# Four reorderings around the second layer's attentions of a two-layer decoder: a tail step moved behind the mixture's end, a ScalarE copy behind a group of exponentials, a TensorE score ahead of a projection

## The chip, the cores and the metric

The kernel runs on one core of one Trainium2 chip. The metric is the device time of one execution in microseconds (us); smaller is better. Engines that matter here: TensorE (matmuls; the profile lists its weight loads apart as PEld and its matmuls as PE), VectorE (DVE), ScalarE (ACT), GpSimd (POOL) and SyncE (SP), which issues the transfers. Each engine works through its own list of instructions in order, and they wait for each other on semaphores.

## The reference, cut to what matters

Two decoder layers over x of 32 sequences x 128 tokens x 128 features. Layer 0 (a recurrence, two attentions with a feed-forward part, a mixture of experts) ends with the mixture. Then come the two parts that the change touches, and a second mixture:

```python
x = _layernorm(x + mixture(x))                      # layer 0's end
# layer 1: self-attention, 16 heads of 8, rotary positions
scores = einsum('bhqd,bhkd->bhqk', rope(q), rope(k)) / sqrt(8)
out = softmax(scores) @ v
x = _layernorm(x + out @ Wo + bo)
# layer 1: cross-attention on ctx, no softmax: silu, with masked scores giving 0
scores = where(mask == 0, -1e9, einsum('bhqd,bhkd->bhqk', q, k) * SCALE)
x = _layernorm(x + (silu(scores) @ v) @ Wo.T)
```

## The kernel before

All of x stays on the chip as X[token, sequence, feature]. Every stage is a list of steps written out by hand for each engine; the order in the text is the order on the engine. Semaphores count finished pieces: `need(eng, s, n)` and `eng.wait_ge(s, n)` stop an engine until s has reached n.

**The mixture of layer 0** (tail0_pe, tail0_act, tail0_dve, tail0_pool) goes over n = 0..7 blocks of four sequences and 8 experts each. On VectorE, `acc(k)` adds an expert's output (line 1496 is its operation), `measure` takes the statistics of a finished block (lines 1228 and 1231), GpSimd's `root` makes 1/sqrt of the variance (lines 1243 and 1245, a power), and VectorE's `finish(n)` writes the normalised block into X (line 1237). The first steps of the self-attention are called from inside this tail as `next_step(t)`.

**The self-attention of layer 1** (attn1_pe, attn1_act, attn1_dve, attn1_pool) has one step per sequence t. TensorE: `score(t)` (line 1679, four matmuls in four groups of 32 rows, into banks 0 to 3), `turn(t-1, 3)` (four transposes, line 1690), `output(t-1)` (lines 1711 and 1716), `project(t+2)` (line 1671), `tokens(t)` (one transpose of X for sequence t+3 into bank 7, line 1664), `turn(t, 0)`, `weigh(t-1)` (probabilities times values, line 1703, in groups of 32 columns, also into bank 7), `turn(t, 1)`, `turn(t, 2)`. The weighing waits until ScalarE has copied the transposed tokens out of the same bank:

```python
pe.wait_ge(l1.xT_sb, min(b + 4, B - 1) + 1)
```

ScalarE: `exps(t, g)` for g = 0..3 (line 1745, four exponentials each), `turned(t, g)` (line 1752, copies the transposed probabilities out of the two ring banks 4 and 5), `tokens(t)` (line 1757, the copy that the weighing waits for). VectorE: `greatest` (line 1811, the maxima that exps needs), values, residual, statistics, rope, heads, turned (line 1817). GpSimd: `keys` (lines 1887 and 1889), `biased`, `inv`.

**The cross-attention of layer 1** (attnx_pe, attnx_act, attnx_dve, attnx_pool) has one step per sequence as well. TensorE: `weigh(t-1)` (line 2001), routing logits (line 1947), `project(t+2)` (lines 1971 and 1972), a routing transpose (line 1941), `turn(t+3)` (line 1963), `output(t-1)` (line 2009), `key(t+2)` (line 1980), `score(t+1)` (line 1989). ScalarE: four silu (line 2042), heads (line 2048), turned (line 2053), a copy (line 1952), keys (line 2036). VectorE: four masks (line 2095), `residual` (line 2101, reads the bank of `output`, with the statistics of lines 2103 and 2105), `values` (line 2082), `queries` (line 2087, 128x512). `project` and the logits share a bank with values and queries, so they wait for the last query expansion; `weigh(b)` waits for the masks of b and for ScalarE's keys of b+2; `score(b)` waits for the silu of b-1.

Of the kernel before, what the change touches and what calls it, by code (L numbers as in the profile page):

```python
# [11 lines left out]
B, T, D = 32, 128, 128  # L12
NB = 4
NIT = B // NB
# [26 lines left out]
def build(nc, ins, out):  # L41
    ctx = ExitStack()
    with ctx:
# [85 lines left out]
        class rk:  # L129
# [5 lines left out]
            exps = sem("rk_exps")  # L135
# [83 lines left out]
        class l1:  # L219
# [5 lines left out]
            turned = sem("l1_turned")  # L225
# [1240 lines left out]
        def tail0_dve(dve, next_step):  # L1466
            def residual(g):
                ff_sum_up(dve, g, bank[7])
                dve.drain()
                measure(dve, ff_site, ff_res).then_inc(ff.stats, 1)  # L1470

            def outer(g):
                outer_sum(dve, g)
                dve.drain()
                measure(dve, sum_site, ff_sum).then_inc(ff.sum_stats, 1)

            def outer_normal(g):
                outer_scaled(dve, g)
                dve.drain()
                measure(dve, g0_site, by4(X4[:, g, :]))  # L1480
                dve.drain()
                squares(dve)

            nc.vector.memset(combine0[1], 0.0)

            def init(n):
                dve.wait_ge(m0.bias, n + 1)
                nc.vector.scalar_tensor_tensor(flat4(m0_res[n % 2]), X4[:, n, :], 2.0, bank[7][:, :],
                                               ALU.mult, ALU.add).then_inc(m0.init, 1)
                dve.drain()  # L1490

            def acc(k):
                n, e = k // E0, k % E0
                dve.wait_ge(m0.down, k + 1)
                for b in range(NB):
                    last = nc.vector.scalar_tensor_tensor(m0_res[n % 2][:, b, :], bank[4 + k % 2][:, b * D:(b + 1) * D],
                                                          combine0[n % 2][:, b, e:e + 1], m0_res[n % 2][:, b, :],
                                                          ALU.mult, ALU.add)
                last.then_inc(m0.acc, 1)
                dve.drain()  # L1500

            def finish(n):
                dve.wait_ge(m0.rstd, n + 1)
                scaled(m0_site, by4(X4[:, n, :]), m0_res[n % 2]).then_inc(m0.out, 1)

            for n in range(NIT + 1):
                first, second, now = n + 2 < NIT, 0 <= n + 1 < NIT, 0 <= n < NIT
                if n == 0:
                    ff_normal(dve, 1)
                if now:  # L1510
                    init(n)
                if n >= 1:
                    acc(n * E0 - 1)
                    measure(dve, m0_site, m0_res[(n - 1) % 2]).then_inc(m0.stats, 1)
                if n >= 1 and second:
                    route_tokens(dve, n + 1)
                if now:
                    acc(n * E0)
                if n == NIT:
                    next_step(0)  # L1520
                if n >= 1:
                    finish(n - 1)
                if n == NIT - 1:
                    l1_tables_first(dve)
                if n == 0:
                    outer(1)
                if now:
                    acc(n * E0 + 1)
                if n == 0:
                    outer_normal(1)  # L1530
                if now:
                    acc(n * E0 + 2)
                if n == 0:
                    route_tokens(dve, 1)
                if first:
                    residual(n + 2)
                if now:
                    acc(n * E0 + 3)
                if second:
                    route_logits(dve, n + 1, bank[7])  # L1540
                    route_choose(dve)
                if n == NIT - 1:
                    l1_tables_second(dve)
                if now:
                    acc(n * E0 + 4)
                if first:
                    ff_normal(dve, n + 2)
                if second:
                    route_share(dve, n + 1)
                if now:  # L1550
                    acc(n * E0 + 5)
                if n == NIT - 1:
                    next_step(-2)
                if first:
                    outer(n + 2)
                if now:
                    acc(n * E0 + 6)
                if first:
                    outer_normal(n + 2)
                if n == NIT - 1:  # L1560
                    next_step(-1)
# [11 lines left out]
        def tail0_pool(pool, next_step):  # L1573
            for n in range(-1, NIT + 1):
                first, g = n + 2 < NIT, n + 2
                if first and n >= 0:
                    ff_inputs(pool, g)
                if n == NIT:
                    next_step(-2)
                    next_step(-1)  # L1580
                if n >= 1:
                    pool.wait_ge(m0.stats, n)
                    root(pool, m0_site, m0_site.mv[:, :, 1], lneps).then_inc(m0.rstd, 1)
                if first:
                    pool.wait_ge(ff.stats, g + 1)
                    root(pool, ff_site, ff_site.mv[:, :, 1], lneps).then_inc(ff.rstd, 1)
                    ff_affine(pool, g)
                    pool.wait_ge(ff.sum_stats, g + 1)
                    root(pool, sum_site, sum_site.mv[:, :, 1], lneps).then_inc(ff.sum_rstd, 1)
                    pool.wait_ge(g0.stats, g + 1)  # L1590
                    root(pool, g0_site, g0_sq, rmseps).then_inc(g0.rstd, 1)
                pool.drain()
# [147 lines left out]
        def attn1_act(act):  # L1740
            def exps(b, g):
                act.wait_ge(l1.maxes, QUAD * b + g + 1)
                need(act, l1.probsT, QUAD * (b - 2) + g + 1)
                for h in range(QUAD):
                    last = nc.scalar.activation(l1_probs[b % 2][:, g, h, :], bank[g][:, h * T:(h + 1) * T], ACT.Exp,  # L1745
                                                bias=l1_nmax[b % 2][:, g, h:h + 1])
                last.then_inc(l1.probs, 1)

            def turned(b, g):
                act.wait_ge(l1.probsT, QUAD * b + g + 1)  # L1750
                need(act, l1.pv, b - 1)
                nc.scalar.activation(l1_probsT[b % 2][:, g, :, :].rearrange("p h t -> p (h t)"), ring1(b, g)[:, :],
                                     ACT.Copy).then_inc(l1.probsT_act, 1)

            def tokens(t):
                act.wait_ge(l1.turned, t + 4)
                nc.scalar.activation(l1_xT[(t + 3) % 3], bank[7][:, 0:T], ACT.Copy).then_inc(l1.xT_sb, 1)

            def step(t):
                now = 0 <= t < B  # L1760
                if t >= 1:
                    turned(t - 1, 3)
                if now:
                    exps(t, 0)
                if t + 3 < B:
                    tokens(t)
                if now:
                    exps(t, 1)
                    exps(t, 2)
                    turned(t, 0)  # L1770
                    exps(t, 3)
                    turned(t, 1)

            return step
# [179 lines left out]
        def attnx_pe(pe):  # L1954
# [57 lines left out]
            def step(t):  # L2012
                if t >= 1:
                    weigh(t - 1)
                if t > ROUTED_AFTER:
                    routed_logits(pe, t - ROUTED_AFTER - 1)
                if 0 <= t + 2 < B:
                    project(t + 2)
                if t >= ROUTED_AFTER:
                    routed_tokens(pe, t - ROUTED_AFTER)  # L2020
                if t + 3 < B:
                    turn(t + 3)
                if t >= 1:
                    output(t - 1)
                if 0 <= t + 2 < B:
                    key(t + 2)
                if 0 <= t + 1 < B:
                    score(t + 1)

            return step  # L2030

# [539 lines left out]
        def _(pool):  # L2571
# [34 lines left out]
            step = attn1_pool(pool)  # L2606
            tail0_pool(pool, step)
            nc.gpsimd.memset(w2_l1[0:128 - REST, :, PAIRS, :], 0.0)
            for t in range(B + 2):
                step(t)  # L2610
                if t in (20, 24):
                    lx_mask(pool, (t - 20) // 4)
# [53 lines left out]
        def _(dve):  # L2666
# [22 lines left out]
            attention_dve(dve)  # L2689
            step = attn1_dve(dve)  # L2690
            tail0_dve(dve, step)
            for t in range(1, B + 2):
                step(t)
                if t == 4:
                    lx_prepare(dve)
# [61 lines left out]
```

## Time and profile before

| what | value |
|---|---|
| median of 3 runs | 1959.65 us (1958.86 to 1960.54) |
| the profiled execution: its own time | 1960.54 us |
| the profiled execution: its span | 1958.8 us |
| TensorE matmuls busy | 1870.1 us, 95% |
| VectorE busy | 1417.7 us, 72% |
| ScalarE busy | 1214.4 us, 62% |
| GpSimd busy | 562.3 us, 29% |

The span goes from the first to the last instruction of one profiled execution; the run's own time has 1.7 us more around it. An engine's busy share is an average over stages that have different limits, so each stage has to be read by itself.

### The profile page before, as it was taken

How to read it: one execution, taken by the hardware profiler on the slowest of the kernel's cores; microseconds unless marked ns; L12 is line 12 of the kernel's file. 1: busy time of each engine (PE TensorE's matmuls, PEld its weight loads, DVE VectorE, ACT ScalarE, POOL GpSimd, SP SyncE). 2: the span in 40 equal slices, each digit the busy share in tenths (PEclk: the TensorE clock that was granted, in tenths of full speed). 3: DMA queues.
4: the chain of work that ended last, by engine and by line, in shares of the span. 5: the costliest groups of instructions: out<-in, count | busy, mean ns of one | idle time of the engine just before them, and what ended most of it. 6: DMA issues, size and time to landing. Idle time of an engine off the chain costs nothing.

```text
span 1958.8 us, 48644 instructions
## 1 busy us (share of the span) xinstructions
PE 1870.1 (95%) x17206; PEld 1498.5 (77%) x17206; DVE 1417.7 (72%) x3593; ACT 1214.4 (62%) x4022; POOL 562.3 (29%) x894
## 2 busy tenths in 40 slices
PE   7999999999999999999989999989999899899998
PEld 5888888888888888888867777767776566677775
DVE  6678788887888878767757667678888799545443
ACT  2667677676776767878644445467887677333333
POOL 2222223223222221112122212134555477211100
PEclk9999999999999999999999999999999999999999
DMA  7100000000000000000000000000000400000000
GB/s 220 46 2 2 2 2 2 2 2 2 1 2 2 2 2 1 2 2 2 2 1 1 1 1 1 1 12 2 2 3 2 131 18 3 1 1 11 12 7 17
DMA packets 30231, 25.74 MB, mean 13 GB/s; under 512 B 5277, under 2 KB 26789, under 8 KB 29993
## 3 DMA queue, kind: packets, MB, share of 16 engines
q1 hardware_dynamic: 29992, 22.62, 4.0%
q8 instruction: 142, 2.33, 0.5%
q14 instruction: 97, 0.79, 0.1%
HBM read 20.52 MB, written 2.10 MB: 12 GB/s over the span
## 4 chain that ended last, share of the span: by engine, by line
issue 43%; PE 27%; DVE 8%; POOL 8%; ACT 5%; POOLq 5%; SPq 2%; DVEq 1%; DMA 0%; PEldq 0%; PEld 0%; ACTq 0%
PE bank L1318 6%; PE bank L1310 5%; ACT wbig L1745 4%; DVE work L2095 3%; POOL work L1119 3%; PE bank L2248 2%; PE bank L2235 2%; PE bank L2237 2%; PE bank L1679 2%; SPq L2509 2%; POOLq L1122 2%; DVE work L1811 1%; POOLq L1096 1%; POOL H L1123 1%; POOL work L1097 1%
## 5 line engine op out<-in xcount | busy, mean ns | idle before, releaser
L782 ACT ACTIVATE work<-bank,work 128x128 f32<-128x128 f32 x1024 | 364.8, 406 | 195.7 <-DVE work L880 195.7
L551 PE MATMUL bank<-work,wbig 128*128 128x128 f32 x2048 | 262.4, 277 | 3.6 <-ACT work L845 3.6
L782 ACT ACTIVATION_READ_ACCUMULATOR work<-bank,work 128x1 f32 x1024 | 250.0, 244 | 0.0
L551 PEld LDWEIGHTS bank<-work,wbig 128*128 128x128 f32 x2048 | 246.2, 194 | 4.2 <-ACT work L845 3.8
L887 DVE TENSOR_TENSOR work<-work 128x512 f32<-128x512 f32 x256 | 179.0, 699 | 20.1 <-issue 1.3
L797 ACT ACTIVATE work<-bank 128x512 f32<-128x512 f32 x256 | 170.9, 668 | 28.3 <-PE bank L564 28.3
L880 DVE TENSOR_REDUCE work<-bank 128x4 f32<-128x512 f32 x256 | 159.1, 685 | 33.6 <-PE bank L590 33.6
L564 PE MATMUL bank<-ident,work 128*128 128x128 f32 x1024 | 158.0, 277 | 17.9 <-DVE work L887 17.6
L564 PEld LDWEIGHTS bank<-ident,work 128*128 128x128 f32 x1024 | 113.6, 140 | 66.7 <-issue 38.8
L1387 ACT ACTIVATE work<-bank,col_b 128x512 f32<-128x512 f32 x128 | 87.5, 689 | 107.2 <-PE bank L1310 107.0
L1117 POOL TENSOR_TENSOR work<-work,lneps 128x1 f32<-128x1 f32 x64 | 15.5, 243 | 478.9 <-DVE work L1059 478.9
L2399 DVE TENSOR_TENSOR work<-wff,bank 128x320 f32<-128x320 f32 (+1 forms) x128 | 62.5, 489 | 123.6 <-ACT wff L2318 123.1
L1745 ACT ACTIVATE wbig<-bank,work 128x128 f32<-128x128 f32 x512 | 144.7, 406 | 4.7 <-DVE work L1811 4.7
L1318 PEld LDWEIGHTS bank<-wff,work 128*128 128x128 f32 x1024 | 123.3, 191 | 24.5 <-issue 24.5
L590 PEld LDWEIGHTS bank<-work 64*128 64x128 f32 x2048 | 135.1, 188 | 4.0
L791 ACT ACTIVATE work<-bank 128x512 f32<-128x512 f32 x192 | 132.0, 688 | 5.2 <-PE bank L551 5.2
L590 PE MATMUL bank<-work 64*128 64x128 f32 x2048 | 135.0, 271 | 0.0
L557 PE MATMUL bank<-wbig,work 128*128 128x512 f32 x256 | 134.0, 606 | 0.8 <-ACT work L791 0.8
L611 PE MATMUL bank<-wbig,work 128*128 128x128 f32 x1024 | 131.3, 281 | 0.9 <-DVE work L875 0.9
L900 DVE COPY work<-bank 128x512 f32<-128x512 f32 x128 | 88.7, 693 | 54.6 <-PE bank L557 53.7
L574 PE MATMUL bank<-work 128*64 128x128 f32 x2048 | 127.8, 276 | 0.0
L574 PEld LDWEIGHTS bank<-work 128*64 128x64 f32 x2048 | 112.3, 137 | 19.1 <-issue 17.0
(344 smaller groups left out, 4093.7 us busy)
## 6 DMA issues: line engine op xcount, KB each, us to landing
wbig<-in_moe_w SPq DMA_DIRECT2D x2, 1536.0 KB, 9.9
work<-in_mask_l SPq DMA_DIRECT2D x8, 256.0 KB, 3.1
out<-X SPq DMA_DIRECT2D x8, 256.0 KB, 2.3
H<-in_moe_w SPq DMA_DIRECT2D x3, 512.0 KB, 7.4
wff<-in_moe_w SPq DMA_DIRECT2D x1, 1024.0 KB
X<-in_x SPq DMA_DIRECT2D x1, 512.0 KB, 4.1
wbig<-in_sa_wq SPq DMA_DIRECT2D x1, 512.0 KB, 3.7
wbig<-in_sa_wk SPq DMA_DIRECT2D x1, 512.0 KB, 4.6
```

The source lines that it names most:

```text
L551: last = nc.tensor.matmul(o[:, j * T:(j + 1) * T], w[:, t * 128:(t + 1) * 128], src, start=True, stop=True)
L557: nc.tensor.matmul(ring(step, place)[:], cT, wv[:, j * 512:(j + 1) * 512], start=True, stop=True)\
L564: last = nc.tensor.transpose(o[:, h * T:(h + 1) * T], at_probs[:, g, h, :], ident[:])
L574: last = nc.tensor.matmul(o[odd * DH0:(odd + 1) * DH0, t * T:(t + 1) * T], at_v[u % 2][:, head * DH0:(head + 1) * DH0], at_probsT[:, 2 * h ...
L590: last = nc.tensor.matmul(bank[2 * pair + odd][:, h * T:(h + 1) * T], at_q[u % 2][p:p + DH0, t, :], at_k[u % 2][p:p + DH0, t, :], start=Fa ...
L782: last = nc.scalar.activation(at_probs[:, g, h, :], bank[g][:, h * T:(h + 1) * T], ACT.Exp, bias=at_nmax[:, g, h:h + 1], accum_out=at_den[ ...
L791: nc.scalar.activation(dst.rearrange("p t n -> p (t n)"), ring(step, place)[:, :], ACT.Copy, scale=DH0 ** -0.5 if piece < 2 else 1.0).then ...
L797: nc.scalar.activation(at_probsT[:, g, :, :].rearrange("p h t -> p (h t)"), ring(step, place)[:, :], ACT.Copy).then_inc(at.probsT_sb, 1)
L880: nc.vector.tensor_reduce(at_nmax[:, g, :], bank[g][:, :].rearrange("p (h t) -> p h t", h=GH), AX.X, ALU.max, negate=True).then_inc(at.max ...
L887: nc.vector.tensor_tensor(at_probs[:, g, :, :], at_probs[:, g, :, :], at_recip[:, g, :].unsqueeze(2).to_broadcast([128, GH, T]), ALU.mult)\
L1318: last = nc.tensor.matmul(bank[4 + k % 2][:, b * D:(b + 1) * D], m0_h[k % 2][:, t, b * T:(b + 1) * T], w2_l0[:, k % E0, t, :], start=(t == ...
L1745: last = nc.scalar.activation(l1_probs[b % 2][:, g, h, :], bank[g][:, h * T:(h + 1) * T], ACT.Exp, bias=l1_nmax[b % 2][:, g, h:h + 1])
```

## The change

It moves calls; no instruction is added or taken away.

- VectorE no longer does `next_step(0)` inside the mixture's tail, ahead of `finish(7)`; the loop that follows the tail begins with step 0 instead of 1.
- GpSimd no longer does `next_step(-1)` ahead of the last `root`; its loop begins with step -1.
- ScalarE's step of the self-attention takes `exps(t, 1)` ahead of `tokens(t)` and `turned(t, 0)` ahead of `exps(t, 2)`.
- TensorE's step of the cross-attention takes `score(t + 1)` ahead of `output(t - 1)` and `key(t + 2)`.

```diff
@@ tail0_dve
                 if now:
                     acc(n * E0)
-                if n == NIT:
-                    next_step(0)
                 if n >= 1:
                     finish(n - 1)
@@ tail0_pool
                 if n == NIT:
                     next_step(-2)
-                    next_step(-1)
                 if n >= 1:
                     pool.wait_ge(m0.stats, n)
                     root(pool, m0_site, m0_site.mv[:, :, 1], lneps).then_inc(m0.rstd, 1)
@@ attn1_act, step
                 if now:
                     exps(t, 0)
+                    exps(t, 1)
                 if t + 3 < B:
                     tokens(t)
                 if now:
-                    exps(t, 1)
+                    turned(t, 0)
                     exps(t, 2)
-                    turned(t, 0)
                     exps(t, 3)
                     turned(t, 1)
@@ attnx_pe, step
                 if t + 3 < B:
                     turn(t + 3)
+                if 0 <= t + 1 < B:
+                    score(t + 1)
                 if t >= 1:
                     output(t - 1)
                 if 0 <= t + 2 < B:
                     key(t + 2)
-                if 0 <= t + 1 < B:
-                    score(t + 1)
@@ GpSimd's program
             nc.gpsimd.memset(w2_l1[0:128 - REST, :, PAIRS, :], 0.0)
-            for t in range(B + 2):
+            for t in range(-1, B + 2):
                 step(t)
@@ VectorE's program
-            for t in range(1, B + 2):
+            for t in range(B + 2):
                 step(t)
```

## Rows read from the trace of the kernel before

**Rows 1.** The page, part 1: busy time, share of the span and instructions.

```profile
PE 1870.1 (95%) x17206; PEld 1498.5 (77%) x17206; DVE 1417.7 (72%) x3593; ACT 1214.4 (62%) x4022; POOL 562.3 (29%) x894
```

**Rows 2.** Busy time by stretch: us, length, engines in order, PEclk, DMA share, GB/s.

```profile
1296.00:1298.00 2.00, 1.64 (x8) 1.25 (x12) 0.51 (x1) 1.74 (x6) 1.46 (x3) 0.55 0.00 0
...
1334.00:1336.00 2.00, 2.00 (x47) 2.00 (x42) 1.23 (x5) 2.00 (x9) 1.37 (x3) 0.50 0.03 8
...
1400.00:1500.00 100.00, 93.53 (x1397) 71.77 (x1397) 85.17 (x206) 81.20 (x275) 54.73 (x85) 1.00 0.01 2
1560.00:1660.00 100.00, 93.05 (x1296) 66.34 (x1296) 96.04 (x216) 75.34 (x192) 75.53 (x78) 1.00 0.04 11
```

**Rows 3.** Timeline at the hand-over: start, duration, engine, line, operation, tiles, [idle before <-releaser].

```profile
1291.51 1.26 DVE L1811 TENSOR_REDUCE work<-bank 128x4 f32<-128x512 f32 x2
...
1292.02 1.02 POOL L1245 TENSOR_TENSOR work<-work,half 128x4 f32<-128x4 f32 x1
...
1297.39 2.09 PE L1679 MATMUL bank<-wbig,work 32*128 32x512 f32 x8
...
1298.10 1.11 DVE L1237 TENSOR_SCALAR X<-work 128x128 f32<-128x128 f32 x4
...
1299.54 1.29 DVE L1811 TENSOR_REDUCE work<-bank 128x4 f32<-128x512 f32 x2 [0.34 <-PE bank L1679]
```

**Rows 4.** Timeline of one step of the self-attention.

```profile
1403.86 0.34 PEld L1679 LDWEIGHTS bank<-wbig,work 32*128 32x128 f32 x8 [0.51 <-issue]
...
1406.15 1.14 ACT L1745 ACTIVATE wbig<-bank,work 128x128 f32<-128x128 f32 x4
...
1407.21 0.28 ACT L1757 ACTIVATE work<-bank 128x128 f32<-128x128 f32 x1
1407.34 0.42 PEld L1690 LDWEIGHTS bank<-ident,wbig 128*128 128x128 f32 x4 [0.35 <-ACT wbig L1745]
...
1407.38 2.17 ACT L1745 ACTIVATE wbig<-bank,work 128x128 f32<-128x128 f32 x8
1407.92 0.82 PEld L1703 LDWEIGHTS bank<-work 128*32 128x32 f32 x32 [0.17 <-issue]
...
1409.82 0.86 PEld L1690 LDWEIGHTS bank<-ident,wbig 128*128 128x128 f32 x8 [0.20 <-ACT wbig L1745]
...
1409.86 1.22 ACT L1745 ACTIVATE wbig<-bank,work 128x128 f32<-128x128 f32 x4
...
1411.19 0.34 PEld L1679 LDWEIGHTS bank<-wbig,work 32*128 32x128 f32 x8 [0.51 <-issue]
```

**Rows 5.** Timeline of one step of the cross-attention.

```profile
1604.22 0.28 DVE L2101 TENSOR_TENSOR work<-bank,X 128x128 f32<-128x128 f32 x1
...
1605.26 0.74 DVE L2087 SCALAR_TENSOR_TENSOR work<-bank,col_l1x_bq,work 128x512 f32<-128x512 f32 x1
...
1606.07 0.30 PEld L1947 LDWEIGHTS bank<-gate,wff 128*128 128x128 f32 x2 [0.57 <-issue]
...
1607.18 0.30 PEld L2009 LDWEIGHTS bank<-wsmall,work 128*128 128x128 f32 x2
...
1607.40 0.30 PEld L1980 LDWEIGHTS bank<-work,wsmall 128*128 128x128 f32 x2
...
1607.82 0.31 PEld L1989 LDWEIGHTS bank<-work 32*128 32x128 f32 x8
...
1608.33 0.28 DVE L2101 TENSOR_TENSOR work<-bank,X 128x128 f32<-128x128 f32 x1
...
1608.89 0.82 PEld L2001 LDWEIGHTS bank<-work 128*32 128x32 f32 x32 [0.76 <-DVE work L2095]
```

**Rows 6.** Timeline: a projection with nothing ahead of it, and VectorE's answer.

```profile
1533.40 0.49 PE L1711 MATMUL bank<-wsmall,work 128*128 128x128 f32 x2 [0.96 <-DVE work L1834]
...
1533.93 0.29 DVE L1848 TENSOR_TENSOR work<-bank,work 128x128 f32<-128x128 f32 x1 [0.58 <-PE bank L1711]
```

**Rows 7.** Line 1989, the cross-attention's scores: min/median/max ns, first and last start.

```profile
L1989 PEld LDWEIGHTS bank<-work x256: 181/182/184, 1537.0 to 1666.2; 32*128 32x128 f32 x128
```

## The prediction, made before the changed kernel was run

> **What bounds the kernel now.** I read the page's busy shares first [rows 1]: TensorE is busy for 95% of the span. That does not say that TensorE sets the pace in the places that the change touches, so I cut the span by stage. The diff touches three stretches: the hand-over from the mixture of experts to the second layer's self-attention (near 1290 us), that self-attention (32 steps), and the masked cross-attention behind it (32 steps). In the stage table [rows 2] see that the two stages differ: in the self-attention TensorE is busy for 93.5 of 100 us, VectorE for 85 and ScalarE for 81; in the cross-attention VectorE leads with 96.
>
> Then the timeline of one step each. Self-attention [rows 4]: a score starts at 1403.86 and the next at 1411.19, 7.33 us a step. The last group of exponentials starts at 1409.86 and ends 1.22 later at 1411.08, and the next score follows 0.11 behind it: the score waits for ScalarE. TensorE had loaded its last transpose by 1410.68 (1409.82 + 0.86). So ScalarE's queue paces this stage, and TensorE has only a little slack: going into another tile shape costs 0.17 (transposes' loads end at 1407.76, the weighing's begin at 1407.92), so the score could have begun at 1410.85. Slack: 1411.19 - 1410.85 = 0.34.
>
> Cross-attention [rows 5]: VectorE's residual sum comes at 1604.22 and again at 1608.33, and the rows show no idle time ahead of it. The output projection that it reads is loaded at 1607.18 and takes two matmuls, 0.49 when nothing is prefetched [rows 6], so it is there by 1607.67: 0.66 early. VectorE is in front, and TensorE waits for it: the routing logits of line 1947 start at 1606.07, 0.07 after the query expansion ends (1605.26 + 0.74 = 1606.00), with 0.57 of idle ahead of them. The scores start at 1537.0 first and at 1666.2 last, 31 intervals [rows 7]: 129.2 / 31 = 4.17 us a step.
>
> **Edit 1, VectorE's and GpSimd's step 0 and -1 taken out of the mixture's tail.** Nothing is removed; VectorE's step 0 now stands behind finish(7), GpSimd's step -1 behind root(...) and the memset. finish(7) waits for GpSimd's power, which ends at 1292.02 + 1.02 = 1293.04, and takes 1.11 (1298.10). So the first maximum moves from 1291.51 to 1293.04 + 0.05 + 1.11 = 1294.20: 2.7 later [rows 3]. Before, finish(7) stood in a gap: it ended at 1299.21, and the next maximum came only at 1299.54, with the score. Nothing is won back by its leaving. Behind the maximum are the exponentials, the transposes and score 1, all of which move by 2.7. GpSimd's keys(1) now starts behind the power's end at 1293.04 and the memset, while score 1, which reads it, moves from 1297.39 to about 1300: 7 us later, cost nothing, covered by the exponentials of step 0. TensorE's clock: it was already down to 0.55 at 1296 to 1298, after TensorE had little to do, and that score took 2.09, where one at full clock holds TensorE for 1.07 to 1.14 [rows 2, 3, 5]. TensorE now waits 2.7 longer ahead of it, so the low clock comes again and may last on: between 0 and 0.95 (once more such a score), I take 0.5. Together 3.2.
>
> **Edit 2, ScalarE's step of the self-attention.** The copy tokens(t) (line 1757, 0.28) moves behind the second group of exponentials, turned(t, 0) ahead of the third. The same instructions stand ahead of the last exponential as before, so ScalarE's sum up to it is unchanged. But weigh(t-1) on TensorE waits for that copy (xT_sb, in weigh). Now the copy starts at 1407.21 and ends at 1407.49, while the weighing starts at 1407.92: covered by the transposes of line 1690. A group of exponentials takes 1.00 (eight of them 2.17: 0.25 apart) [rows 4]. So the copy ends at 1408.49; with 0.18 for the three semaphore waits in between (the shortest such answer is 0.05, exponential to transpose) the weighing starts at 1408.67, 0.75 late. Queued behind it: turn(t, 1), turn(t, 2), then score(t+1). They have 0.34 of slack, so the score is 0.41 late, and ScalarE waits for it at its next step: the loop closes with 7.74 us. Nobody is served by the earlier turned(t, 0): turn(t, 2), which needs its ring bank, comes after the weighing anyway. tokens exists for t up to 28 and the weighing from t = 1: 28 steps x 0.41 = 11.5. Lower bound: without the 0.20 of tile change ahead of the score the slack is 0.54: 28 x 0.21 = 5.9.
>
> **Edit 3, TensorE's step of the cross-attention.** score(t+1) moves ahead of output(t-1) and key(t+2). VectorE's residual(t-1) waits for the output projection. The new loop [rows 5, 6]: query expansion ends, 0; logits 0.07; the output's old load at 1607.18, so 1.18; plus 0.20 for the change to four row groups (score's load begins 0.12 behind key's, while full loads overlap by 0.08: 1607.18 + 0.30 against 1607.40), 1.38; the score holds TensorE for 1.07 (1607.82 to 1608.89), 2.45; the output's matmuls to VectorE's start 0.53 (1533.40 to 1533.93), 2.98; residual, statistics, values and query expansion 1.78 (1604.22 to 1606.00). Sum 4.76 against 4.17: 0.59 a step. VectorE idles, and behind its residual wait statistics, values, queries and the next masks. The scores' earlier start serves nobody: the masks stand behind queries. A second loop goes over ScalarE: key(t+2) is later too, ScalarE's keys copy stands ahead of its silu, and weigh waits for k_sb. Logits to logits that way: 1.11 + 0.20 + 1.07 + 0.22 (output) + 0.53 + 0.28 (a copy of that size, as tokens' [rows 4]) + 0.10 (two answers of 0.05) + 0.99 (weighing 0.82 and the change back 0.17) = 4.50: shorter, so not binding, but it holds most of the loss up if a term above is too large. 30 steps have both score and output: 30 x 0.59 = 17.7. In the two steps ahead of them the keys copy is 1.07 late each with no VectorE work to cover it: between 0 and 2.1, I take 2. Together 19.7.
>
> At a change of tile shape the rows show 0.17 (transposes to weighing), 0.20 (weighing to transposes) and 0.20 (key to score) [rows 4, 5]. The Trainium skill, page "TensorEngine Tiling (Array Packing)", section "Tiling Modes", says that going from one tiling mode to another drains TensorE. By that rule the cross-attention gets a fourth change per step (128 to row groups, back, to column groups, back) where it had three; if the change were free the loop would be 4.56 instead of 4.76. The trace agrees, with 0.17, 0.20 and 0.20 at three such places.
>
> **Sum.** 3.2 + 11.5 + 19.7 = 34.4. The profiled execution took 1960.54 (span 1958.8 and 1.7 around it): 1994.9; the median of the runs is 0.9 below it: **1994.0 us**, 1.75% slower.
>
> **The rivals.**
> - The tile changes cost nothing at their new places (hidden under the drain of the matmuls): 2.7 + 5.9 + 30 x 0.39 = 20.3, so 1980. For it: only three places show the gap. Against: each of these shows it.
> - TensorE's clock falls in the steps themselves. At 1334 to 1336, after one late VectorE step, it stood at 0.50 [rows 2]. TensorE now idles 0.4 to 0.6 more a step. A weighing at half clock would add about its own 1.9 (1407.92 to 1409.82 [rows 4]); in 8 steps 15: 2009. Against: TensorE still is busy for over 85% of a step. The Trainium skill, page "TensorE: Matmul & The Clock Gate", section "Why this matters for your kernels", warns of idle gaps between bursts of matmuls; by it the longest new gap, at 1291 to 1295, is the one that would cost, and that is in the sum already.
> - Faster: the cross-attention is really TensorE's, and the score moved ahead fills its wait of 0.57. A step of 4.17 - 0.57 - 0.05 = 3.55 saves 18.6 in 30 steps, against 14.7 lost elsewhere: 1955.8, just past the edge. It decides only if all of TensorE's wait goes; VectorE, busy for 96 of 100 us, leaves at most 0.17 a step.
> - The change does nothing: both stages' pacing engines absorb the shift, only the hand-over's 2.7 is left: 1962.4. It needs a slack over 0.75 on TensorE in the self-attention and one over 1.27 ahead of the residual sum; the rows show 0.34 and 0.66.
>
> **How the numbers follow.** Forecast 0.77 (its own range 1988 to 2001), free tile changes 0.08, clock 0.08, faster 0.04, nothing 0.03. The measurement can tell 0.2%, 3.9 us, from no change. The range goes from the free tile changes to part of the clock case, 1980 to 2006. Faster 0.04, same 0.03, slower 0.93.
>
> **What the changed profile would show.** First maximum of the self-attention near 1294.2 instead of 1291.5, ahead of it VectorE's wait for GpSimd. Score to score 7.74 us for t = 1 to 28 and at most 7.33 behind, TensorE waiting for ScalarE's line of tokens ahead of the weighing, none ahead of the score. In the cross-attention 4.76 us a step, VectorE waiting about 0.6 for the output projection in each, VectorE's busy share down to some 84%. Wrong, if TensorE's matmuls of the output are there before the masks end, or if the copy's delay is hidden under the transposes.

## The result, and the profile of the changed kernel

| | before | after |
|---|---|---|
| median of 4 runs, us | 1959.62 (1958.86 to 1960.54) | 1993.70 (1992.31 to 1995.60) |
| ratio, 95% interval | | 1.0174 [1.0161, 1.0188] |
| profiled execution: time, span, us | 1960.54, 1958.8 | 1992.70, 1991.0 |

The change costs 34.1 us between the medians; 34.4 was forecast. Line numbers of the code behind the hand-over are three lower than in the kernel before (the score of the self-attention is L1676, that of the cross-attention L1986).

Where the 32.2 us between the two profiled spans lie, read from the starts of the scores. Each stage is cut into its beginning and its steady part:

| stretch, us | before | after | difference |
|---|---|---|---|
| start to self-attention's score 0 | 1288.94 | 1287.41 | -1.5 |
| score 0 to score 2 | 16.75 | 21.18 | +4.4 |
| score 2 to score 31 | 215.30 | 226.45 | +11.15 |
| last score to cross-attention's score 0 | 15.98 | 15.74 | -0.2 |
| cross-attention, score 0 to score 3 | 12.43 | 17.07 | +4.6 |
| score 3 to score 31 | 116.72 | 132.55 | +15.8 |
| last score to the end | 292.67 | 290.54 | -2.1 |

The first and the last line do not belong to the change: score 0 starts between 1287.3 and 1290.6 in the profiles of this study, whatever the kernel, and the last line is told below.

The page's part 1 answers to [rows 1]; TensorE and VectorE do 9 and 4 us more of busy time in 32 us more of span:

```profile
PE 1879.4 (94%) x17206; PEld 1501.0 (75%) x17206; DVE 1421.4 (71%) x3593; ACT 1213.6 (61%) x4022; POOL 563.3 (28%) x894
```

Busy time by stretch, columns as in [rows 2]: the hand-over, the middle of the self-attention, the beginning and the middle of the cross-attention.

```profile
1294.00:1296.00 2.00, 0.90 (x4) 0.71 (x5) 2.00 (x5) 1.72 (x7) 0.54 (x1) 0.56 0.00 0
1296.00:1298.00 2.00, 1.62 (x7) 0.90 (x5) 1.27 (x5) 1.99 (x8) 0.65 (x1) 0.50 0.00 0
1298.00:1304.00 6.00, 5.69 (x24) 3.82 (x25) 2.96 (x6) 3.17 (x11) 1.52 (x3) 0.50 0.00 0
...
1420.00:1520.00 100.00, 89.18 (x1312) 68.07 (x1311) 81.11 (x196) 77.37 (x260) 51.59 (x81) 1.00 0.01 2
1557.00:1564.00 7.00, 6.45 (x53) 4.00 (x49) 3.55 (x7) 3.08 (x7) 0.00 (x0) 0.51 1.09 342
1580.00:1680.00 100.00, 86.79 (x1137) 58.95 (x1130) 86.15 (x189) 65.83 (x169) 69.53 (x67) 1.00 0.04 10
```

See three things. In the two middles every engine is less busy than before and the granted clock is full (1.00): the steps have grown by waiting. VectorE's share in the cross-attention has gone from 96 to 86 of 100. And at both beginnings the clock stands at its lower level (0.50: 1.2 of 2.4 GHz): from 1294.2 on for 10.2 us (3.4 us before), and for 6.8 us at 1557.1, where it did not fall before.

The hand-over, timeline; it answers to [rows 3]:

```profile
1290.48 1.02 POOL L1245 TENSOR_TENSOR work<-work,half 128x4 f32<-128x4 f32 x1
1291.54 2.11 DVE L1237 TENSOR_SCALAR X<-work 128x128 f32<-128x128 f32 x4 [1.47 <-POOL work L1245]
1291.64 0.94 POOL L2605 MEMSET H<- 64x1024 f32 x1
1292.55 0.75 POOL L1884 TENSOR_TENSOR work<-wbig 128x256 f32<-128x256 f32 x1
1293.44 1.09 POOL L1886 TENSOR_TENSOR wbig<-work 128x512 f32<-128x512 f32 x1
1293.57 1.28 DVE L1808 TENSOR_REDUCE work<-bank 128x4 f32<-128x512 f32 x2
1295.09 0.18 PEld L1661 LDWEIGHTS bank<-ident,X 128*128 128x128 f32 x1 [5.42 <-DVE wbig L1838]
```

VectorE waits 1.47 for GpSimd's power, runs finish(7), and only then takes the first maximum: at 1293.57, which is 6.16 behind score 0 (1287.41), where it was 2.57 (1291.51 - 1288.94). TensorE sits idle for 5.42. But finish(7), the four operations of L1237, took 2.11 and not 1.11. GpSimd was at work beside it from 1291.64 on, with the memset and then keys(1).

A step of the self-attention, timeline; it answers to [rows 4]:

```profile
1428.21 0.31 PEld L1676 LDWEIGHTS bank<-wbig,work 32*128 32x128 f32 x8 [0.17 <-issue]
...
1430.47 2.16 ACT L1742 ACTIVATE wbig<-bank,work 128x128 f32<-128x128 f32 x8
1431.66 0.42 PEld L1687 LDWEIGHTS bank<-ident,wbig 128*128 128x128 f32 x4 [0.20 <-ACT wbig L1742]
1432.47 0.34 ACT L1754 ACTIVATE work<-bank 128x128 f32<-128x128 f32 x1
1432.98 0.85 PEld L1700 LDWEIGHTS bank<-work 128*32 128x32 f32 x32 [0.90 <-issue]
...
1434.91 0.86 PEld L1687 LDWEIGHTS bank<-ident,wbig 128*128 128x128 f32 x8 [0.20 <-issue]
1435.93 0.31 PEld L1676 LDWEIGHTS bank<-wbig,work 32*128 32x128 f32 x8 [0.17 <-issue]
```

Score to score is 1435.93 - 1428.21 = 7.72, and so is the median of the 31 intervals. The weighing (L1700) has 0.90 of idle ahead of it, where it had 0.17: the transposes' loads end at 1432.08, the copy of the tokens ends at 1432.81, and the weighing follows. Ahead of the score there is now only the change of tile shape, 0.17; it no longer waits for ScalarE.

A step of the cross-attention, timeline; it answers to [rows 5]:

```profile
1634.44 0.31 PEld L1986 LDWEIGHTS bank<-work 32*128 32x128 f32 x8 [0.17 <-issue]
1635.51 0.30 PEld L2006 LDWEIGHTS bank<-wsmall,work 128*128 128x128 f32 x2 [0.76 <-issue]
1636.04 0.29 DVE L2098 TENSOR_TENSOR work<-bank,X 128x128 f32<-128x128 f32 x1 [0.57 <-PE bank L2006]
1636.26 0.37 ACT L2033 ACTIVATE work<-bank,col_l1x_bk 128x128 f32<-128x128 f32 x1 [1.05 <-PE bank L1977]
1636.74 0.85 PEld L1998 LDWEIGHTS bank<-work 128*32 128x32 f32 x32 [0.71 <-issue]
1637.09 0.74 DVE L2084 SCALAR_TENSOR_TENSOR work<-bank,col_l1x_bq,work 128x512 f32<-128x512 f32 x1
1637.91 0.30 PEld L1944 LDWEIGHTS bank<-gate,wff 128*128 128x128 f32 x2 [0.32 <-issue]
1639.21 0.31 PEld L1986 LDWEIGHTS bank<-work 32*128 32x128 f32 x8 [0.17 <-issue]
```

Score to score is 4.77. The output projection (L2006) is loaded 1.07 behind the score's load, and VectorE's residual sum waits 0.57 for it. Line 2098 by itself, what its engine waited for (us, times), says that this is so in nearly every step, and where the scores lie (line 1986, min/median/max ns, first and last start):

```profile
  PE bank L2006: 16.9, 28
...
L1986 PEld LDWEIGHTS bank<-work x256: 181/184/333, 1550.8 to 1700.6; 32*128 32x128 f32 x128
```

149.6 in 31 intervals, against [rows 7]'s 129.2.

### The profile page after: what moved, and what is told of

Its sections match the earlier page's. It is cut to its first block, busy times and chain, and to the rows that moved or that the text cites. A ratio compares the mean times of both kernels' runs of the same rounds, so it can differ in the third digit from the quotient of the medians.

```text
span 1991.0 us, 48644 instructions
## 1 busy us (share of the span) xinstructions
PE 1879.4 (94%) x17206; PEld 1501.0 (75%) x17206; DVE 1421.4 (71%) x3593; ACT 1213.6 (61%) x4022; POOL 563.3 (28%) x894
## 4 chain that ended last, share of the span: by engine, by line
issue 61%; POOL 17%; POOLq 10%; PE 10%; SPq 2%; DMA 0%; DVE 0%; ACT 0%; DVEq 0%; ACTq 0%
POOL X L2132 3%; POOL work L1119 3%; PE bank L2245 2%; PE bank L2232 2%; PE bank L2234 2%; SPq L2506 2%; POOLq L1122 2%; POOL wbig L1886 2%; POOLq L1096 1%; POOL H L1123 1%; POOL work L1245 1%; POOL X L1896 1%; POOL work L1097 1%; POOLq L1885 1%; POOLq L2131 1%
## 5 line engine op out<-in xcount | busy, mean ns | idle before, releaser
L797 ACT ACTIVATE work<-bank 128x512 f32<-128x512 f32 x256 | 168.6, 659 | 29.6 <-PE bank L564 29.6
L791 ACT ACTIVATE work<-bank 128x512 f32<-128x512 f32 x192 | 129.6, 675 | 4.5 <-PE bank L551 4.5
```

Source lines behind the costliest of these rows:

```text
L791: nc.scalar.activation(dst.rearrange("p t n -> p (t n)"), ring(step, place)[:, :], ACT.Copy, scale=DH0 ** -0.5 if piece < 2 else 1.0).then ...
L797: nc.scalar.activation(at_probsT[:, g, :, :].rearrange("p h t -> p (h t)"), ring(step, place)[:, :], ACT.Copy).then_inc(at.probsT_sb, 1)
```

## The experiments

Differences to the kernel before are taken between medians of runs on the same chip.

**The three edits, one at a time.** First the hand-over alone:

```diff
-                if n == NIT:
-                    next_step(0)
...
                     next_step(-2)
-                    next_step(-1)
...
-            for t in range(B + 2):          (GpSimd)
+            for t in range(-1, B + 2):
...
-            for t in range(1, B + 2):       (VectorE)
+            for t in range(B + 2):
```

> Edit 1 alone (VectorE's step 0 behind finish(7), GpSimd's step -1 behind the last root); the rest as before. Theory A (each edit loses in its own place): the first maximum comes 2.1 to 2.7 us after where it was, TensorE's clock stays at half for some 10 us instead of 3.4, so that score 2 is 4.4 us later than before; 1964, ratio 1.0015 to 1.0025, and 7.33 us a step in the self-attention and 4.17 in the cross-attention as before. Theory B (the steps got longer because their start was disturbed, not by their order): steps of over 7.5 us with this edit too, 1970 or more.

1963.09 against 1960.23, ratio 1.0017 [1.0008, 1.0026]: +2.9. The first maximum comes 6.15 behind score 0, the clock is at 0.5 for 10.2 us, the first two intervals between scores are 12.19 and 9.47 (8.44 and 8.31 before), and from there on the step is 7.33 as before. The attention stage as a whole takes 235.6 against 232.05, +3.6. That is less than the 4.9 of the first two intervals, because another one got shorter: score 5 to 6, where four memsets hold VectorE, took 10.15 with the clock at 0.5 before (at 1334 in [rows 2]) and takes 9.11 here, where the clock stays at 1.00.

The order of ScalarE alone:

```diff
                     exps(t, 0)
+                    exps(t, 1)
                 if t + 3 < B:
                     tokens(t)
                 if now:
-                    exps(t, 1)
+                    turned(t, 0)
                     exps(t, 2)
-                    turned(t, 0)
```

> Edit 2 alone (ScalarE's order of tokens, turned(t, 0) and the exponentials). Theory A: 7.72 us a step for 28 steps, 11 to 12.5 us more in all, 1971.5 (ratio 1.006), first maximum and cross-attention as before. Theory B: 7.33 us a step, within 2 us of before.

1968.59, ratio 1.0042 [1.0028, 1.0055]: +8.4. The step is 7.72, the stage 243.7, +11.7. In the timeline of a step the weighing stands behind the late copy, as in the changed kernel:

```profile
1428.38 0.34 ACT L1757 ACTIVATE work<-bank 128x128 f32<-128x128 f32 x1
...
1428.90 0.85 PEld L1703 LDWEIGHTS bank<-work 128*32 128x32 f32 x32 [0.90 <-issue]
```

In this execution 4.4 us are missing outside the stage: its score 0 starts 1.7 earlier, and the stretch behind the last cross-attention score is 2.7 shorter. The cross-attention between them is unchanged (129.11).

The order of TensorE alone:

```diff
+                if 0 <= t + 1 < B:
+                    score(t + 1)
                 if t >= 1:
                     output(t - 1)
                 if 0 <= t + 2 < B:
                     key(t + 2)
-                if 0 <= t + 1 < B:
-                    score(t + 1)
```

> Edit 3 alone (score ahead of output and key in the cross-attention). Theory A: 4.77 us a step against 4.17, VectorE idle 0.4 to 0.6 ahead of each residual sum, and a fall of TensorE's clock in the first steps as in the full change (there 4.6 us over three steps); 18 to 21 us more, about 1979.5 (ratio 1.010). Theory B: the edit alone costs at most half of that, since part of the loss comes with the later start of the stage.

1979.39, ratio 1.0097 [1.0083, 1.0111]: +19.2. The step is 4.77, the stage 149.4, +20.3; the first two intervals are 5.46 and 6.78 (4.13 and 4.16 before), with the clock at 0.5 for 6.8 us from 1540.5, which is in the second of them. Every part of the cross-attention's loss is there with this edit alone.

This run also prices the clock in a stage that it does not edit. In its self-attention the clock fell for 6.8 us at 1294.8 (3.4 before), and score 1 to 2 took 9.49 instead of 8.31. It did not fall at 1334, and score 5 to 6 took 9.12 instead of 10.15. The row that answers to the second of [rows 2]:

```profile
1334.00:1336.00 2.00, 2.00 (x56) 1.66 (x47) 1.86 (x7) 2.00 (x8) 1.32 (x3) 1.00 0.03 8
```

The stage as a whole came out at 231.9 against 232.05.

The three edits sum to 2.9 + 8.4 + 19.2 = 30.5, where the whole change costs 34.1; by stages, where the scatter outside falls away, they sum to 3.6 + 11.7 + 20.3 = 35.6 against 15.6 + 20.5 = 36.1.

**Which half of the ScalarE edit.** Only the copy later:

```diff
                     exps(t, 0)
+                    exps(t, 1)
                 if t + 3 < B:
                     tokens(t)
                 if now:
-                    exps(t, 1)
                     exps(t, 2)
                     turned(t, 0)
```

> Half of edit 2: exps(t, 1) ahead of tokens(t), but turned(t, 0) stays behind exps(t, 2). Theory A (the weighing waits for the tokens copy): as long as with the whole of edit 2, 7.72 us a step, 1971.5. Rival (the copy turned(t, 0) ahead of the third exponentials is what costs, by delaying the exponentials): as before, 7.33 us a step, 1959.6.

1970.34, ratio 1.0048 [1.0034, 1.0062]: +10.1, step 7.72. The stage takes 242.1, 1.7 less than with the whole edit: score 5 to 6 took 9.54 instead of 11.14, again without and with a fall of the clock. Only the copy of turned(t, 0) earlier:

```diff
                     exps(t, 1)
-                    exps(t, 2)
                     turned(t, 0)
+                    exps(t, 2)
```

> The other half of edit 2: turned(t, 0) ahead of exps(t, 2), tokens(t) where it was. Theory A: the same sum on ScalarE up to the last exponential and nobody served earlier, so 7.33 us a step and 1959 to 1961. Rival (turn(t, 2) on TensorE waited for the ring bank, so the early copy wins something, or the copy delays the exponentials): 0.1 us a step or more either way, 3 us in all.

1960.02 against 1960.27, ratio 1.0000 [0.9991, 1.0010], step 7.33. In its timeline the weighing is back at 0.17:

```profile
1406.23 0.28 ACT L1757 ACTIVATE work<-bank 128x128 f32<-128x128 f32 x1
...
1406.95 0.82 PEld L1703 LDWEIGHTS bank<-work 128*32 128x32 f32 x32 [0.17 <-issue]
```

So the loss is the late copy's whole, and the early turned(t, 0) neither costs nor gives.

**Which order on TensorE.** These two tell the loop over the residual sum from the loop over ScalarE's keys. Output, score, key:

```diff
                 if t >= 1:
                     output(t - 1)
-                if 0 <= t + 2 < B:
-                    key(t + 2)
                 if 0 <= t + 1 < B:
                     score(t + 1)
+                if 0 <= t + 2 < B:
+                    key(t + 2)
```

> Cross-attention order output, score, key: only key(t+2) stands behind the score, the projection is where it was. Theory A has two loops: the one over the residual sum (4.76) is now as before the change, the one over key, ScalarE's copy of the keys and the weighing is left; from rows it is 4.50 us a step: 30 x 0.33 = 10, plus some 3 in the first steps: 1973. Rival (only the projection counts, key has slack): 4.17 a step, 1960 to 1962.

1976.35, ratio 1.0084 [1.0069, 1.0099]: +16.1, step 4.65. The output is ahead again, and still 16.1 of the 19.2 stay. Timeline of a step:

```profile
1607.63 0.30 PEld L1947 LDWEIGHTS bank<-gate,wff 128*128 128x128 f32 x2 [0.20 <-issue]
...
1609.16 0.31 PEld L1989 LDWEIGHTS bank<-work 32*128 32x128 f32 x8
1609.54 0.28 DVE L2101 TENSOR_TENSOR work<-bank,X 128x128 f32<-128x128 f32 x1
1610.23 0.30 PEld L1980 LDWEIGHTS bank<-work,wsmall 128*128 128x128 f32 x2 [0.76 <-ACT work L2053]
1610.76 0.37 ACT L2036 ACTIVATE work<-bank,col_l1x_bk 128x128 f32<-128x128 f32 x1 [1.05 <-PE bank L1980]
1611.24 0.85 PEld L2001 LDWEIGHTS bank<-work 128*32 128x32 f32 x32 [0.71 <-issue]
```

The residual sum (L2101) waits for nothing. The loop goes routing logits (L1947), output, score (L1989), key projection (L1980), keys copy on ScalarE (L2036), weighing (L2001) and logits again: 1.10 + 0.43 + 1.07 + 0.53 + 0.48 + 1.04 = 4.65. It is the prediction's second loop, and nothing hid it here. Key, score, output:

```diff
-                if t >= 1:
-                    output(t - 1)
                 if 0 <= t + 2 < B:
                     key(t + 2)
                 if 0 <= t + 1 < B:
                     score(t + 1)
+                if t >= 1:
+                    output(t - 1)
```

> Cross-attention order key, score, output: only the projection stands behind the score. Theory A: the loop over the residual sum alone gives 4.77 us a step plus key's 0.22 moved ahead of it, which also stood ahead of nothing before: 4.77 to 4.99, 1979 to 1985. Rival (the loss came from key and the silu behind it): below 4.5 us a step, 1970 or less.

1983.05, ratio 1.0118 [1.0103, 1.0133]: +22.8, step 5.00, 0.22 over the changed kernel's: the key's two loads now stand ahead of the output as well. Timeline; two starts of the logits are 5.00 apart, and VectorE's wait has grown from 0.57 to 0.70:

```profile
1634.45 0.30 PEld L1947 LDWEIGHTS bank<-gate,wff 128*128 128x128 f32 x2 [1.16 <-issue]
...
1637.58 0.29 DVE L2101 TENSOR_TENSOR work<-bank,X 128x128 f32<-128x128 f32 x1 [0.70 <-PE bank L2009]
...
1639.45 0.30 PEld L1947 LDWEIGHTS bank<-gate,wff 128*128 128x128 f32 x2 [1.16 <-issue]
```

The first interval tells which of the two calls hurts at the beginning of the stage: 4.13 here, as before the change, where the key keeps its place, and 5.46 in the run with only the key behind the score.

**What the low clock at the hand-over costs.** The whole change, with 45 transposes of an identity into an unused bank while TensorE waits (work added; what is computed stays):

```diff
             def tokens(t):
+                if t == 0:
+                    pe.wait_ge(m0.acc, EXPERTS - 1)
+                    idle_passes(45, bank[4])
                 need(pe, l1.v_sb, min(t, B - 1) + 1)
```

> The whole change, and in TensorE's wait at the hand-over 45 transposes of the identity (0.11 us each, some 4.9 us) into a bank that is free, so that TensorE is at work while it waits for the first values. Clock theory: half clock at the hand-over lasted 10.2 us and cost some 1 to 2 us in scores 1 and 2; with the passes it is gone or shorter there, score 2 comes 1 to 2 us sooner, 1992. Rival (the whole 4.4 us up to score 2 is VectorE's wait for finish): as the whole change, 1993.7, with the clock high.

1993.58, ratio to the kernel before 1.0172 [1.0155, 1.0189]: nothing against the changed kernel's 1.0174. The passes kept the clock up where they ran, and it fell behind them:

```profile
1290.00:1300.00 10.00, 9.24 (x77) 7.68 (x75) 7.92 (x26) 3.02 (x12) 4.00 (x5) 1.00 0.00 1
1300.00:1308.00 8.00, 6.96 (x32) 4.86 (x31) 4.11 (x10) 5.17 (x19) 2.18 (x3) 0.57 0.00 0
```

The fall now comes at 1300.9 and lasts 6.8 us instead of 10.2; the first two intervals are 11.89 and 9.21 (11.98 and 9.20 in the changed kernel). So the first interval waited for VectorE's late maximum and not for a faster clock; what a clock that never falls would give was not measured: the fall was moved, not removed.

**Why finish(7) took twice its time.** The first edit again, with GpSimd's memset moved from the hand-over behind its step 10:

```diff
-            nc.gpsimd.memset(w2_l1[0:128 - REST, :, PAIRS, :], 0.0)
...
                 step(t)
+                if t == 10:
+                    nc.gpsimd.memset(w2_l1[0:128 - REST, :, PAIRS, :], 0.0)
```

> Edit 1 alone, with GpSimd's memset of 64x1024 moved from ahead of its loop to behind step 10. With edit 1 finish(7) ran beside that memset and took 2.11 us, where before it took 1.11. Theory (the two engines were in each other's way): finish(7) takes 1.11 again, though keys(1) now stands where the memset did and may collide instead (then 1.1 to 2.1); first maximum 5.1 us behind score 0 instead of 6.15; 1 us less than with edit 1 alone. Rival (the four operations are slower there for another reason, TensorE's clock or their operands): 2.11 as with edit 1 alone.

1963.10 against 1959.68, ratio 1.0018 [1.0009, 1.0027]; the edit with the memset in its place had 1.0017. finish(7) still takes 2.25, because keys(1) moved up into the memset's place:

```profile
1291.74 2.25 DVE L1237 TENSOR_SCALAR X<-work 128x128 f32<-128x128 f32 x4 [1.47 <-POOL work L1245]
1291.86 0.80 POOL L1884 TENSOR_TENSOR work<-wbig 128x256 f32<-128x256 f32 x1 [0.16 <-issue]
1292.80 1.10 POOL L1886 TENSOR_TENSOR wbig<-work 128x512 f32<-128x512 f32 x1
```

The memset by itself was not the cause. The kernel before has the same meeting elsewhere, two operations of the same line with a GpSimd operation beside the first:

```profile
1787.33 0.72 POOL L2467 TENSOR_TENSOR work<-work 128x320 f32<-128x320 f32 x1
1787.39 0.99 DVE L1237 TENSOR_SCALAR X<-C,work 128x128 f32<-128x128 f32 x2 [0.51 <-POOL work L1245]
```

That first one took 0.73, the second, with GpSimd done, 0.33. No run was made that keeps GpSimd idle beside the moved finish(7), so the cause rests on coincidences, but they are many. In the traces of all 14 kernels line 1237 runs 128 times each, and every operation with no GpSimd operation beside it took 0.33 to 0.35. All 40 that took over 0.4 lie beside a GpSimd operation and end 0.08 to 0.09 behind that one's end, or 0.15 where they stand behind another of their kind. Not all GpSimd work does it: in the changed kernel the fourth operation of finish(7) had started some 0.13 ahead of the second one of keys(1) (L1886) and took 0.34, while the first had started 0.10 ahead of the memset and took 1.12; and powers of 128x1 left line 1237 at 0.34.

**Other ways with the copy.** If the late copy hurts because ScalarE is ahead of TensorE in the loop, taking it off ScalarE should help the kernel before:

```diff
-                if t + 3 < B:            (ScalarE)
+                if t < 0:
                     tokens(t)
...
+            def tokens(t):               (VectorE)
+                dve.wait_ge(l1.turned, t + 4)
+                nc.vector.tensor_copy(l1_xT[(t + 3) % 3], bank[7][:, 0:T]).then_inc(l1.xT_sb, 1)
...
                     greatest(t, 2)
+                    if t + 3 < B:
+                        tokens(t)
                     greatest(t, 3)
```

> The kernel before, with the tokens copy of the self-attention given to VectorE, between its third and fourth maximum (from t = 0). Theory A (ScalarE's queue sets the step, 0.21 of it is this copy: the steps without tokens take 7.13 instead of 7.34): 28 steps of 7.13, 6 us less, 1954 (0.997). Rival (VectorE, with 0.5 us of idle a step, or TensorE's 0.34 of slack, takes over): 7.34 or more, 1960.

1953.92, ratio 0.9971 [0.9960, 0.9981]: 5.8 faster, step 7.12. The copy costs VectorE 0.28 between two maxima, and ScalarE's twelve exponentials run through:

```profile
1401.62 3.20 ACT L1745 ACTIVATE wbig<-bank,work 128x128 f32<-128x128 f32 x12
1402.76 0.28 DVE L1858 COPY work<-bank 128x128 f32<-128x128 f32 x1
```

The kernel before also has one dear step in this stage, score 5 to 6, 10.15: four memsets of the next stage's buffers (2.11 together) stand ahead of a maximum, and 1.0 of it is the fall of the clock. Spread over VectorE's steps 29 to 32, on top of the edit before:

```diff
         def lx_prepare(dve):
...
-            for v in lx_v:
-                nc.vector.memset(v, 0.0)
...
                 step(t)
+                if t >= B - 3 and t <= B:
+                    nc.vector.memset(lx_v[t - (B - 3)], 0.0)
+            dve.drain()
             attnx_dve(dve)
```

> As the run with the tokens copy on VectorE, and VectorE's four memsets for the cross-attention (2.4 us, behind step 4) spread over steps 29 to 32. Step 5 to 6 took 10.15 us before with 7.34 around it. Theory: that step goes down to some 7.2, 2.8 us less: 1951. Rival: the memsets cost the same in the last steps, 1954.

1950.00, ratio 0.9949 [0.9936, 0.9963]: 9.7 faster than the kernel before, the best of the study. The dear step fell from 8.83 (with the edit before, where the clock did not fall in it) to 7.12, and the whole stage takes 223 (line 1679, first and last start), against 232. That step is 1.7 of the 3.9 between the two medians; most of the rest lies, in the two profiles, behind the stage, where the run without the spread memsets has two more falls of the clock. The scores of the stage:

```profile
L1679 PEld LDWEIGHTS bank<-wbig,work x256: 181/184/333, 1288.8 to 1511.8; 32*128 32x128 f32 x128
```

Last, the same with 14 identity transposes at the hand-over:

```diff
             def tokens(t):
+                if t == 0:
+                    pe.wait_ge(m0.acc, EXPERTS - 1)
+                    idle_passes(14, bank[4])
```

> As the run before it, and 14 transposes of the identity in TensorE's first wait at the hand-over (1.6 us). Clock theory: TensorE's clock no longer falls at 1296, scores 1 and 2 come some 1.5 us sooner: 1949.5. Rival, after 45 passes in the whole change moved the fall and did not remove it: 1951, with the fall elsewhere.

1950.45, ratio 0.9951 [0.9938, 0.9963]: no gain over 1950.00 in the medians. The profile is of the slowest of its five executions, 1951.84. There the clock stays up at the hand-over (1.00 from 1294 to 1302, where it was 0.57 at 1296 to 1300), and the interval there is 7.12 instead of 8.33. But it falls ahead of the cross-attention, where it had not. With the passes the stretch between the two stages is 1.0 longer and the first interval of the cross-attention 0.2, which gives the gain back. This need not be so in each execution: the fastest of the five took 1946.53, with a mean granted clock of 0.995 against 0.991 in the profiled one, and it has no trace. The same 7 us without and then with the passes:

```profile
1527.00:1534.00 7.00, 5.18 (x65) 3.19 (x63) 4.55 (x9) 5.61 (x11) 0.42 (x1) 1.00 0.72 224
```

```profile
1527.00:1534.00 7.00, 6.72 (x30) 4.76 (x34) 2.87 (x6) 4.51 (x9) 0.85 (x2) 0.52 0.61 184
```

## Why the prediction came out, point by point

- **Time and sign: right**, 1993.7 against 1994.0. The steady steps carry it. That it came within 0.3 us is luck: in the two profiles the stretches that the forecast speaks of cost 36.1, 1.7 more than it said, and stretches that it left out took 3.8 back, 1.5 ahead of the first score and 2.3 behind the two stages. These move by as much from one run to the next: the profiles differ by 32.2, the medians by 34.1.
- **Self-attention step 7.74: right**, 7.72. The copy ends 1.00 later behind its step's first exponential (2.34 for 1.34), the weighing starts 0.73 later behind the transposes than before (idle of 0.90 for 0.17; 0.75 forecast), and 0.39 of it is left at the score (0.41). The half-edits show that the copy does it and the other does nothing. 28 steps were to cost 11.5. Of these, 27 lie between score 2 and score 31: 11.1 by the forecast, 11.15 measured, of which 1.05 fell on score 5 to 6 alone, where the clock is low both before and after.
- **Cross-attention step 4.76: right**, 4.77, with VectorE's wait of 0.57 in 28 steps and its busy share at 86 of 100 (84 forecast). The output's load stands 1.07 behind the score's, as in the sum. The order key, score, output adds the 0.22 that such a sum gives for the key. The last two intervals grew by 0.30 and 0.34 only, where the forecast counted two more full steps.
- **The second loop: there, but priced 0.15 too low.** 4.50 was forecast, 4.65 measured where it is alone. The terms that were small: copy with its answers 0.48 for 0.38, weighing with its change 1.04 for 0.99. In the changed kernel it is not the longest, so the sum did not feel it; but only 0.12 lies between the two loops.
- **Changes of tile shape are not free: right**, 0.17 or 0.20 in each of the rows that show one by itself, and both steps came out with them in the sum; 7.54 and 4.56 would have been the steps without. The rival that counted them as nothing (1980) falls.
- **The first maximum 2.7 late: too small.** It came 3.6 later. The term "finish(7) takes 1.11" is the one mis-sized: 2.11. It was read where GpSimd was idle beside it, and the edit put it beside GpSimd's work. The Trainium skill, page "GPSIMD Engine Reference", section "Specifications", says that GpSimd's interfaces to SBUF are shared with VectorE, with contention for VectorE instructions in a 2-port mode or with two SBUF inputs. The trace agrees that the two meet (0.34 alone, up to 1.13 beside GpSimd); it does not show in which mode line 1237 ran.
- **Clock at the hand-over 0.5: too small where it can be read by itself.** With the hand-over edit alone, score 0 to score 2 grew by 4.9; 3.6 of it is the first maximum, and 1.3 is left for a clock that was low for 10.2 us instead of 3.4, above the 0.95 that was its upper bound. The run with the score first agrees: 1.2 for 6.8 us instead of 3.4, in the same interval and without an edit of it. In the whole change the two intervals grew by 4.4, against the 3.2 forecast and 0.4 for the late weighing. The terms do not add up there: the late copy alone makes score 1 to 2 0.7 longer (9.01), the clock alone 1.2 (9.47), both together 0.9 (9.20).
- **Beginning of the cross-attention: too small.** Three intervals grew by 4.6; 2 and one 0.59 were forecast. The first grew by 1.33 before the clock fell, where at most 1.07 was counted for a late keys copy. What was missed is a second fall of the clock, 6.8 us at 1557.1, which the edit of TensorE's order brings alone too (at 1540.5). It goes with the late key: all four profiles that have key behind score have it, with 6.8 us, and of the others without passes none is low for over 3.4 us at the beginning of this stage. Why TensorE waits more there (the two earliest steps lack an output) is argued and was not tested.
- **Not forecast, and of the other sign: the end, -2.1.** Before, the clock fell twice behind the cross-attention, after it did not, apart from the fall at the very end that every profile has. Over the 14 profiles this stretch takes 290.0 to 290.6 with no such fall (three), 291.2 to 292.5 with one (eight) and 292.7 to 292.8 with two (three), and no edit touches it. The kernel before:

```profile
1671.00:1676.00 5.00, 5.00 (x49) 4.72 (x37) 0.98 (x5) 0.56 (x2) 3.23 (x7) 0.66 0.00 0
1678.00:1682.00 4.00, 3.63 (x18) 3.53 (x18) 2.05 (x5) 1.98 (x3) 0.00 (x0) 0.57 0.00 0
```

- **Clock in the steps (2009): no.** The granted clock is 1.00 over both middles, with TensorE busy for 87 to 89 of 100. **Faster (1955.8) and nothing (1962.4): no**; both slacks were about what the rows said, as both steps came out within 0.02 of the sums that use them.

## What to carry to other kernels

A reorder on one in-order queue is priced by two numbers from one step's timeline: how much later the moved result comes, and how much slack its reader has; only what exceeds the slack is paid, and it is paid in every step. Write down every loop that closes through the moved work: here a second one stood 0.12 behind the first, and mending only the first gave back 3 of 19 us. A duration read where a neighbouring engine was idle is a lower bound once the edit moves the operation beside that engine's work. And count the falls of TensorE's clock in both profiles before comparing two times that lie a few us apart.

## What the runs showed of the hardware that was not expected

- A VectorE tensor_scalar of 128x128 fp32 took 0.34 alone and 0.55 to 1.13 beside a GpSimd memset or tensor_tensor of 128x128 to 128x512, ending 0.08 behind it; those that had started 0.12 to 0.14 ahead of the GpSimd operation kept their 0.34.
- A fall of the clock that lasted 3.4 us cost about 1 us wherever it fell: 1.0 at score 5 to 6 of the self-attention (10.15 against 9.11 and 9.12 without it), 1.0 in the second interval of the unedited cross-attention (5.13 and 5.10 in two runs, 4.16 without it), 1.2 at the hand-over (8.33 against 7.12), some 1.1 behind the cross-attention.
- Filling one idle stretch of TensorE moved the clock's fall to a later stretch: from 1294.2 (10.2 us) to 1300.9 (6.8 us) in one kernel, and from 1296 to 1526.9 in the profiled execution of another, both times with no gain in the median.
- Executions of one program differ by where these falls lie: the kernel before took 1956.1 with a mean granted clock of 0.994 and 1961.8 with 0.990. In the profiles score 0 starts between 1287.3 and 1290.6 and the last stretch takes 290.0 to 292.8, so an edit worth 3 us is better read between two scores of its stage than from the whole time.
